# Matmuls on constant data in front of waiting TensorE steps, in the prologue and for the last batch of a fused decoder layer

**Profile.** The page is one execution under the profiler, slowest core; times in us unless marked ns, Lnnn a source line. Parts: engine busy times, 40 slices in busy tenths (PEclk is TensorE's granted clock), DMA queues, the critical chain, the costliest instruction groups (busy, mean ns, idle before and its releaser), DMA issues.

```text
span 893.8 us, 24077 instructions
## 1 busy us (share of the span) xinstructions
PE 817.6 (91%) x9200; PEld 681.3 (76%) x9200; DVE 626.3 (70%) x1170; ACT 363.2 (41%) x588; POOL 196.2 (22%) x220
## 2 busy tenths in 40 slices
PE   3769999999999999999999999999999999999874
PEld 2548787887878787787978788787878878787743
DVE  3357686876778686777868687786868767786552
ACT  3324435253444525243453625344352534444230
POOL 2411221303022220303122130312213030212111
PEclk8779999999999999999999999999999999999997
DMA  5660404032040403113040402204040321300000
GB/s 174 219 197 11 140 26 139 15 91 74 19 132 24 139 12 121 42 44 115 17 139 24 126 25 80 82 12 139 24 139 12 99 64 32 108 25 12 13 1 12
DMA packets 64364, 65.26 MB, mean 73 GB/s; under 512 B 6982, under 2 KB 60390, under 8 KB 63974
## 3 DMA queue, kind: packets, MB, share of 16 engines
q1 hardware_dynamic: 64332, 64.81, 23.9%
HBM read 43.53 MB, written 20.97 MB: 72 GB/s over the span
## 4 chain that ended last, share of the span: by engine, by line
PE 55%; DVE 19%; issue 9%; ACT 8%; DMA 4%; SPq 3%; DVEq 1%; POOL 0%; ACTq 0%; POOLq 0%
PE ps_B L421 17%; PE ps_A L421 8%; DVE nmax L911 5%; PE ps_B L644 5%; DVE r L873 3%; PE ps_B L624 3%; ACT p_old L779 3%; PE ps_A L532 3%; DMA q_st<-shift 3%; PE ps_A L523 3%; PE ps_B L579 2%; ACT p_x L835 2%; PE ps_A L475 2%; PE ps_B L448 2%; PE ps_A L503 2%
## 5 line engine op out<-in xcount | busy, mean ns | idle before, releaser
L1130 POOL TENSOR_TENSOR cq_lo<-x,cq_hi 128x512 fp32r<-128x512 f32 x32 | 41.1, 1285 | 415.3 <-ACT cq_hi L824 415.3
L911 DVE TENSOR_REDUCE nmax<-ps_A 128x4 f32<-128x1024 f32 (+1 forms) x96 | 114.1, 1217 | 15.9 <-PE ps_A L475 13.6
L805 ACT COPY cv<-ps_B 120x512 f32<-120x512 f32 x32 | 18.8, 586 | 166.2 <-PE ps_B L579 166.2
L475 PE MATMUL ps_A<-mask_b,ident_b 64*128 64x256 bf16 (+2 forms) x768 | 77.1, 278 | 0.0
L421 PE MATMUL ps_B<-w_xo_hi,cq_hi 128*128 128x256 f32 x256 | 73.5, 287 | 3.6 <-POOL cq_lo L1130 3.6
L984 DVE TENSOR_REDUCE nmax_x<-ps_B 128x8 f32<-128x960 f32 x64 | 71.0, 1152 | 7.6 <-PE ps_B L609 7.6
L644 PE MATMUL ps_B<-p_x,cv 120*32 120x256 f32 x1024 | 68.1, 383 | 7.7 <-ACT p_x L835 7.7
L835 ACT ACTIVATE p_x<-ps_B 120x1024 f32<-120x1024 f32 x64 | 64.5, 1026 | 26.0 <-PE ps_B L629 26.0
L421 PE MATMUL ps_B<-x_hi,w_xq_hi 128*128 128x256 f32 x256 | 74.5, 291 | 0.0
L990 DVE STREAM_TRANSPOSE turned<-ps_B 128x256 f32<-128x256 f32 x64 | 28.6, 447 | 63.2 <-PE ps_B L644 62.9
L421 PE MATMUL ps_B<-w_xo_lo,cq_hi 128*128 128x256 f32 x256 | 71.9, 281 | 0.0
(11 more groups left out here) (147 smaller groups left out, 2196.9 us busy)
## 6 DMA issues: line engine op xcount, KB each, us to landing
q_st<-scr_q SPq DMA_DIRECT2D x64, 128.0 KB, 2.5
k_st<-scr_k SPq DMA_DIRECT2D x64, 128.0 KB, 2.5
x_T<-in_xT SPq DMA_DIRECT2D x16, 256.0 KB, 3.2
scr_q<-q_hi SPq DMA_DIRECT2D x16, 256.0 KB, 3.3
scr_q<-q_lo SPq DMA_DIRECT2D x16, 256.0 KB, 3.5
scr_k<-k_hi SPq DMA_DIRECT2D x16, 256.0 KB, 3.6
scr_k<-k_lo SPq DMA_DIRECT2D x16, 256.0 KB, 3.8
q_st<-scr_q SPq DMA_DIRECT2D x64, 64.0 KB, 2.4
```

What stands on the lines that cost most here:

```text
L475: mm = nc.tensor.matmul(diag, ident_b[rows, part, :], mask_b[rows, which, part, 0:per, sub], start=False, stop=True, skip_group_check=True)
L911: nc.vector.tensor_reduce(dst, src, AX.X, ALU.max, negate=True).then_inc(s, 1)
L1130: nc.gpsimd.tensor_tensor(lo, o_raw[n % 2][:], hi.bitcast(F32), ALU.subtract).then_inc(sems["pool_b"], 1)
```

**Old kernel.**

- time, median of 3 runs: 898.06 us (897.29 to 907.5)
- the profiled execution: its time, its span: 895.64 us, 893.8 us
- TensorE matmuls, busy: 817.6 us (91%), 9200 of them
- VectorE, ScalarE, GpSimd busy: 626.3 us (70%), 363.2 us (41%), 196.2 us (22%)
- granted TensorE clock, mean of the span: 0.975 of full speed
- granted clock in the first four of 40 equal slices, in tenths: 8, 7, 7, 9 (or more)
- granted clock in the last of 40 slices, in tenths: 7
- shares of the chain that ended last: PE 55%, DVE 19%, issue 9%, ACT 8%, DMA 4%

**Task.**

```python
x = layernorm(x + attn(x, Wq, Wk, Wv, Wo))            # 16 heads of 16, causal, ALiBi bias
x = layernorm(x + xattn(x, ctx, Wq, Wk, Wv, Wo, bo))  # 16 heads of 64 over the 120 context tokens
h = x @ weight @ aux_weight1 @ aux_weight2
x = layernorm(x + tanh(h + bias))
```

**Change tried.** A table names eleven places (a step and a batch entry) and a number of matmuls for each. A new function `keep_busy` issues that many: 128 rows x 128 columns of `w_q` hi as the stationary operand, its 512 columns per partition as the moving one, both fp32r, written over the same bank of a PSUM buffer whose contents nothing reads at that time. For entry 0 they stand behind the q and k projection (34 of them); for entries 14 and 15 they stand ahead of the wait with which the named step begins (6, 6, 2, 4, 5, 4, 3, 11, 15 and 7). That is 97 matmuls, all in the unrolled iterations. Nothing else is changed.

```diff
+KEEP_BUSY = {("X.qk", 0): 34, ("C.x2t", 14): 6, ("C.ff", 14): 6, ("B.n2", 15): 2, ("B.n3", 15): 4, ("B.s0", 15): 5,
+             ("B.s2", 15): 4, ("B.s3", 15): 3, ("S.wo", 15): 11, ("C.x2t", 15): 15, ("C.ff", 15): 7}
...
+            def keep_busy(step, b):
+
+                spare = ps["B"][1] if b == 0 else ps["A"][1 - FILLS["A"].index("R.wo") % 2]
+                for _ in range(KEEP_BUSY[step, b]):
+                    nc.tensor.matmul(spare[:, 0, :], w_q[0][:, 0, 0:P], w_q[0][:].rearrange("p k n -> p (k n)"),
+                                     start=True, stop=True)
...
                     mm.then_inc(sems["pe_x"], 1)
+                if isinstance(b, int) and b == 0:
+                    keep_busy("X.qk", 0)
...
             def b_(fill, b, again):
                 S = slot("B", fill)
+                if isinstance(b, int) and (f"B.{fill}", b) in KEEP_BUSY:
+                    keep_busy(f"B.{fill}", b)
                 slot_free("B", fill, b)
...
                     S = slot("S", fill)
+                    if isinstance(b, int) and ("S.wo", b) in KEEP_BUSY:
+                        keep_busy("S.wo", b)
                     slot_free("S", fill, b)
...
             def c_(fill, b, again):
                 S = slot("C", fill)
+                if isinstance(b, int) and (f"C.{fill}", b) in KEEP_BUSY:
+                    keep_busy(f"C.{fill}", b)
                 if fill == "x2t":
                     slot_free("C", fill, b)
                     wait(pe, "dve_s", b, "norm1")
```

**Predicted.** The prediction took TensorE to bound the kernel in the loop, where the change does nothing. From 898.1 us it took 4.7 at the end and 0.5 in the prologue, giving 892.9; it predicted 893 us, range 889.5 to 898.

**Effect.** The edit saved 0.69% of the run time.

| | before | after |
|---|---|---|
| median of 22 runs each, taken side by side | 899.6 us (896.91 to 908.63) | 895.07 us (892.09 to 897.86) |
| ratio, 95% interval | | 0.9931 [0.9913, 0.995] |
| the profiled execution: its time, its span | 895.64 us, 893.8 us | 895.92 us, 894.1 us |
| mean granted clock of the span | 0.975 | 0.982 |

What follows compares the result with a forecast made beforehand.

Steps and rivals of the forecast that it cites:

- 4.7 at the end: Last 60 us: sum of the savings from entry 14's feed-forward product, the value product, and the last transposes and product, 4.7 us.
- the added matmuls hold the clock at 2.4 GHz: Waits of the last 60 us: filling them should keep 2.4 GHz where the clock fell to 0.50, 1.2 GHz.
- One added matmul costs 0.235 us: Every filled wait: one filler, twice the columns of a product of 0.117 us, costs about 0.235 us at full clock.
- No step delayed by more than 0.1 us: Steps behind the fillers: none is expected to start more than 0.1 us later.
- The counts were taken to fit the waits: Filled waits: filler counts fit them, such as 15 taking 3.5 us ahead of transposes that waited 3.9 us.
- the 1.0 us expected from it: Value product at 852.49: 1.2 us instead of 2.50, of which about 1.0 us reaches the scores.
- Entry 14's feed-forward gives 1.8 us: Entry 14's feed-forward product: about 1.5 us instead of 2.72; with the slow work behind it some 1.8 us go.
- The slow work right behind it: Work behind entry 14's feed-forward product: counted with that product in the 1.8 us saved, the rest covered by VectorE.
- The last transposes and the last product give 1.9 us: End of the kernel: transposes 0.64 us instead of 1.10, last product 1.5 instead of 2.91, together 1.9 us.
- The prologue gives 0.5 us, between 0 and 2: Prologue: 34 fillers take 8 us in a 9.20 us DMA wait, delay nothing and save 0.5 us, between 0 and 2.
- The feared case: Prologue: fillers stay at half clock, 14.6 us, 5 us past the wait; some 3 us reach the end, giving 901 us.

**Why the prediction came out right.**

**The main cause.** The kernel is faster because TensorE, kept at work through two waits at entry 14's feed-forward and three at the very end, keeps its clock at 2.4 GHz for the work behind them. With all added matmuls cut from 512 to 32 columns the ratio to before is 1.001 [0.998, 1.004]; with those of the end alone it is 0.9948 [0.9922, 0.9973]. The largest part belongs to the two groups of six ahead of entry 14's feed-forward: alone they give 0.9946 [0.9917, 0.9974], and the change without them gives 0.998 [0.9948, 1.0012], while the five groups of entry 15's cross-attention alone give 1.0003 [0.9978, 1.0028] and the three of the end alone 1.0005 [0.9973, 1.0037]. Without these twelve the clock falls in that wait. In five of six traces it is back after 3.4 us and the fall costs 1.1 us; in one it stayed at half for 13.6 us of nearly unbroken TensorE work and cost 5.5 us. How often this long fall occurs is not shown.

**893 us, range 889.5 to 898: measured 895.07.** The predicted saving was 5.2 us, 4.7 at the end and 0.5 in the prologue; the measured one is 4.5 us by the medians and 6.2 us by the ratio. Of the 2.1 us between 893 and 895.07, 1.5 are that the kernel before took 899.6 us in the runs beside the change and not 898.1. The direction and the bounds held. That the size held is partly luck, because two errors offset each other: the traces of before and after show 2.80 us where the prediction had 4.7 for the end, and the long fall that it did not know of costs 4.4 us more than the short one where it occurs. If it occurred in half of the executions, the mean saving would be 2.8 + 2.2 = 5.0 us. This is an estimate: 58 of the 112 times of before are above 901 us, but other falls lengthen executions too.

**That the added matmuls hold the clock at 2.4 GHz: right.** The granted clock was 1.00 in every window from 822 us through the last product at 884.86 us, where before it fell to 0.50 three times in that part. The Trainium skill says the same as a rule, in "TensorE: Matmul & The Clock Gate", Part 1: the half rate is the default state and activity releases it. The run with matmuls of 32 columns agrees: the instructions without the work gave a ratio of 1.001, and the clock fell at the same three places.

**One added matmul costs 0.235 us: right.** Six took 1.39 us, 0.232 each.

**No step delayed by more than 0.1 us: wrong, and the first mis-sized term.** The counts were taken to fit the waits. The four ahead of the fourth block of row maxima of entry 15's cross-attention, which had waited 0.41 us, take 1.13 us, and the two groups ahead of the third and fourth score blocks end after VectorE has released them. With these two left out, the stretch from the query products to entry 15's add took 33.89 us instead of 34.48 in the one execution measured, with the clock still at 1.00. With all five groups of that cross-attention the stretch is 34.48 us, and 34.49 without any: the value product does take 1.35 us instead of 2.50, about as forecast, but the 1.0 us expected from it is eaten by the added matmuls' own time.

**Entry 14's feed-forward gives 1.8 us: the step that missed most, in both directions.** In the traces of before and after it gives 1.09 us (13.90 against 12.81), of which the faster product is 1.04 (1.68 us instead of 2.72). The slow work right behind it gave almost nothing: the four transposes of 0.85 us left the chain, but VectorE's bias addition of 0.70 us stands there now, and the key product took 3.80 us before and 3.83 after, since the clock was back at 838.5 us. Against the execution with the long fall it gives 4.6 us, and 0.9 more in the stretch behind. I took the length of the slow stretch from a single trace, as if it belonged to the kernel.

**The last transposes and the last product give 1.9 us: right within 0.2.** It is 1.70 us, 12.03 against 13.73, and each of the two values recurs within 0.02 us in all eleven traces, the one with the last three groups and the other without them. The missing part is another delay of more than 0.1 us: behind the seven matmuls ahead of it, the last product starts 1.62 us after the transposes instead of 1.48. The times alone do not show these 1.70 us: with the last three groups only, the ratio was 1.0005, and its interval, which begins at 0.9973, holds both no gain and the 0.998 that 1.70 us would give.

**The prologue gives 0.5 us, between 0 and 2: the low end.** The feared case did not come: the 34 matmuls took 7.89 us and the block behind them still waited 1.79 us for DMA. But that block was not what the work waited for, and the next, behind another DMA, ran at half clock in 1.12 us as before. Alone, the 34 gave 1.0008 [0.9977, 1.0038]. In the traces of before and after, VectorE's row maxima came 0.67 us earlier (31.46 against 32.13 us) and the first exponential 0.16 us later (41.63 against 41.47), with the clock at 0.50 from 36 to 42 us after the change and back at 1.00 from 40 us on before it.

**What stays open.** Why the clock needs 3.4 us in one execution and 13.6 us in another to come back, both with TensorE busy throughout, is not shown. In the one case it fell 6.7 us after entry 14's add and in the other 5.6 us, but this is one execution. How much of the times above 901 us of the kernel before is this fall is argued from the groups of times, not from a trace of that kernel. There is a second source: an execution of 900.36 us with matmuls of 32 columns had no long fall at the end, but one of 6.8 us in the loop at 188 us, which cost 3.8 us and which the change does not touch. Over the eleven traces the spread of 5 us ahead of the end (828.0 to 833.1 us until entry 14's add) comes for the most part from three places: executions are between 1.0 us ahead of that of the kernel before and 1.5 us behind it by 176 us, where the prologue and the first iterations are over, and lose 3.8 to 4.0 us by the fall at 188 us in two traces, and 1.4 to 1.5 us by one of 3.4 us at 804 to 810 us in five. Why these falls occur in some executions only is open, and so is the one time of 902.04 us with the two groups of six alone.

**What to carry to other kernels.**

Where TensorE waits between steps and the granted clock falls in the rows behind, matmuls on constant data into an unread bank are a cheap way to hold it, if they fit the wait: count them by the measured time of one (0.232 us for 512 columns here), and leave them out where the clock stayed up without them, since each one too many delays the step behind. Fill first the wait that has long unbroken TensorE work behind it, because a slow return of the clock costs most there: 4.4 us ahead of the feed-forward, against 2.0 us in the cross-attention, in the one trace of each. That these are the only places where it matters is not shown. Twelve matmuls did most of it here. And when a kernel's times lie in two groups, one trace shows one of them; a term that depends on the clock needs the spread of the times beside it.

**What the runs showed of the hardware.**

After the wait ahead of entry 14's feed-forward the granted clock stayed at 0.50 for about 3.4 us in the traces of five kernels whose waits there were not filled, and for 13.6 us in one, with TensorE 2.00 us busy in each 2 us from 836 us on. The durations agree with the record (7.11 us against 3.83 for 32 matmuls). In the loop it stayed there for 6.8 us in two traces, with TensorE 2.00 us busy in each 2 us from 188 us on, and for 3.4 us in five. The Trainium skill, "TensorE: Matmul & The Clock Gate", Part 1, says that what the gate watches runs freely and is not reset by a kernel's start, so that the point of return varies from run to run by about half a microsecond either way. The traces agree that it varies, but here by 10 us, and the measurement decides. The Trainium skill warns in the same place that the records of the gate can be unreliable; for these stretches the matmuls' own times bear them out.

Transposes follow the clock: four of 128 x 128 took 0.63 us at full clock and 1.10 us at half.
